# A graph-attention layer with a normalised residual: diagonal term from the split product h, x resident, units of four batches

**Trace summary.** The page is one execution under the profiler, slowest core; times in us unless marked ns, Lnnn a source line. Parts: engine busy times, 40 slices in busy tenths (PEclk is TensorE's granted clock), DMA queues, the critical chain, the costliest instruction groups (busy, mean ns, idle before and its releaser), DMA issues.

```text
span 78.2 us, 1887 instructions
## 1 busy us (share of the span) xinstructions
PE 67.7 (87%) x533; PEld 64.1 (82%) x533; DVE 66.0 (84%) x260; ACT 41.5 (53%) x94; POOL 43.3 (55%) x46
## 2 busy tenths in 40 slices
PE   3947999799999999999999999999999999993000
PEld 1307998698999999999999999999999999992000
DVE  1069998764499999999999999999999999999910
ACT  0330607867606193737556473939383735887740
POOL 6300599509699494866758494949395760600000
PEclk9999999999999999999999999999999999999955
DMA  1998106650003104545525282826303030333252
GB/s 19 196 297 242 17 0 193 184 159 8 0 0 102 36 0 137 139 137 135 168 100 172 96 245 71 226 85 191 125 9 134 0 134 16 118 134 134 100 203 99
DMA packets 9574, 8.92 MB, mean 114 GB/s; under 512 B 864, under 2 KB 9440, under 8 KB 9568
## 3 DMA queue, kind: packets, MB, share of 16 engines
q1 hardware_dynamic: 8592, 8.39, 35.1%
q10 hardware_dynamic: 976, 0.46, 2.6%
HBM read 4.65 MB, written 4.19 MB: 113 GB/s over the span
## 4 chain that ended last, share of the span: by engine, by line
PE 78%; DVE 8%; DMA 5%; ACT 2%; issue 2%; ACTq 1%; DVEq 0%
PE ps_o L341 30%; PE ps_o L346 18%; PE ps_h L328 17%; PE ps_x L319 10%; DMA adj_sb<-in_adj_dram 5%; ACT ys L273 2%; DVE count L413 2%; DVE stats L479 1%; DVE at_lo L516 1%; DVE neg_logit L453 1%; DVE neg_max L456 1%; DVE h_lo L462 1%; ACT at_hi L287 1%; PE ps_a L357 1%; DVE ts L471 1%
## 5 line engine op out<-in xcount | busy, mean ns | idle before, releaser
L220 POOL TENSOR_TENSOR zs<-xt,diag_row 128x512 f32<-128x512 f32 x16 | 20.4, 1278 | 17.6 <-PE ps_o L346 14.9
L213 POOL TENSOR_TENSOR xb<-xs,bias_sb 128x512 f32 (+1 forms) x16 | 21.2, 1332 | 0.3 <-DMA bias_sb<-in_L_gnn_bias_dram 0.3
L341 PE MATMUL ps_o<-h_hi,at_hi 128*128 128x256 f32 x64 | 19.3, 302 | 0.2 <-DVE at_lo L516 0.2
L328 PE MATMUL ps_h<-w_sb,xt 128*128 128x128 f32 x128 | 17.8, 285 | 0.4 <-DVE h_lo L462 0.4
L341 PE MATMUL ps_o<-h_hi,at_lo 128*128 128x256 f32 x64 | 18.2, 284 | 0.0
L341 PE MATMUL ps_o<-h_lo,at_hi 128*128 128x256 f32 x64 | 18.1, 283 | 0.0
L328 PEld LDWEIGHTS ps_h<-w_sb,xt 128*128 128x128 f32 x128 | 16.6, 200 | 0.8 <-issue 0.6
L346 PE MATMUL ps_o<-w_diff,zs 128*128 128x128 f32 x128 | 16.9, 275 | 0.0
L273 ACT ACTIVATE ys<-ts,shift,rstd 128x128 f32<-128x128 f32 x38 | 16.1, 482 | 0.0
L264 ACT ACTIVATE std<-mv,eps_col 128x4 f32<-128x4 f32 x16 | 4.8, 297 | 21.2 <-DVE mv L490 21.2
L346 PEld LDWEIGHTS ps_o<-w_diff,zs 128*128 128x128 f32 x128 | 15.7, 192 | 0.0
(11 more groups left out here) (66 smaller groups left out, 47.1 us busy)
## 6 DMA issues: line engine op xcount, KB each, us to landing
xs<-in_x_dram SPq DMA_DIRECT2D x15, 256.0 KB, 2.9
out_dram<-ys SPq DMA_DIRECT2D x15, 256.0 KB, 2.2
xs<-in_x_dram ACTq DMA_DIRECT2D x1, 256.0 KB, 4.3
adj_sb<-in_adj_dram SPq DMA_DIRECT2D x1, 256.0 KB, 3.7
out_dram<-ys SPq DMA_DIRECT2D x2, 128.0 KB, 1.8
w_sb<-in_L_gnn_W_dram ACTq DMA_DIRECT2D x1, 128.0 KB, 6.1
bias_sb<-in_L_gnn_bias_dram ACTq DMA_DIRECT2D x1, 64.0 KB, 6.4
e_col<-in_L_gnn_e_dram ACTq DMA_DIRECT2D x1, 0.5 KB, 4.7
```

The source lines that it names most:

```text
L213: pool.tensor_tensor(xb[:, g, :, :, :].rearrange("p b t f -> p (b t) f"), xs[k][:, :, :, :].rearrange("p b t f -> p (b t) f"), bias_sb[:, ...
L220: pool.tensor_tensor(zs[k % 2][:, :, :, :].rearrange("p b t n -> p b (t n)"), xt[k][:, :, :, :].rearrange("p b t n -> p b (t n)"), diag_ro ...
L328: ins = pe.matmul(ps_h[k % 2][:, t, b, :], xt[k][:, b, t, :], w_sb[:, 1, :], start=True, stop=True)
L341: pe.matmul(ps_o[k % 2][:, t, :, :], a[:, s, t, :], h[k][:, s, :, :], start=(t == 0 and s == 0 and n == 0), stop=False, skip_group_check=True)
```

**Old kernel.**

| | before |
|---|---|
| median of 3 runs | 80.19 us (79.77 to 80.78) |
| span of the profiled execution | 78.2 us |
| TensorE (PE) busy | 67.7 us, 87% |
| TensorE weight loads (PEld) busy | 64.1 us, 82% |
| VectorE (DVE) busy | 66.0 us, 84% |
| ScalarE (ACT) busy | 41.5 us, 53% |
| GpSimd (POOL) busy | 43.3 us, 55% |
| between 28 and 44 us of the span, busy | PE 16.00, DVE 16.00, ACT 9.95, POOL 11.36 us |
| granted TensorE clock, 0 to 72 us | 1.00 of full speed |
| TensorE share of the chain that ended last | 78% |
| from issue to landing, 256 KB of x / of the output | 2.9 / 2.2 us |

**Computes.**

```python
def reference(x, adj, W, e, bias):
    h0 = einsum('bnf,fg->bng', x, W[0])
    h1 = einsum('bnf,fg->bng', x, W[1])
    m = adj > 0
    idx = cumsum(m.reshape(-1)) - 1             # running number of the edge
    vals = e[0][idx].reshape(adj.shape)          # an index beyond the end takes the last value
    A = softmax(where(m, vals, -9e15), axis=1)
    M = eye(256)
    y = einsum('ij,bjg->big', A * M, h0) + einsum('ij,bjg->big', A * (1 - M), h1)
    return layernorm(x + y + bias)               # over the 128 features, eps 1e-5
```

**Modification.** The work unit becomes 128 node rows of four batches (16 units; unit u is half u % 2 of the batches of super-group u // 2). x is wholly resident and loaded ahead without waits. The product by W is made for W[0] - W[1] and W[1] at once, 256 columns wide, from f32r splits of x and W (three products). Its first half is copied out as hd, scaled by the diagonal of A, and added to x plus bias on GpSimd (res); it no longer goes through ps_o. Mixing has 512 columns per product. Batches lie in pairs, interleaved by feature, so that one bn_stats call gives the statistics of two rows as its two halves; bn_aggr is gone. Deviation, inverse and shift are made once for two units; the shift moves to GpSimd. ScalarE normalises three of four rows, VectorE one. Off-edge terms and the scaling of owner move to ScalarE. Loops are unrolled. Lines removed are left out where the kernel above shows them.

```diff
+    GB = 4
+    S = B // GB
+    U = S * T
     C = GB * F
     E = e.shape[1]
     CAP = 200
+    AHEAD = 3
+    RAW = 4
+    RH, RD, RE, RT, RX, RY = 8, 8, 8, 4, 8, 4
...
+        xs = [sb(f"xs{s}", [P, GB, T, F]) for s in range(S)]
+        xt_hi = [sb(f"xt_hi{k}", [P, GB, P], f32r) for k in range(2)]
+        xt_lo = [sb(f"xt_lo{k}", [P, GB, P], f32r) for k in range(2)]
+        h_hi = [sb(f"h_hi{k}", [P, 2, F, 2], f32r) for k in range(RH)]
+        h_lo = [sb(f"h_lo{k}", [P, 2, F, 2], f32r) for k in range(RH)]
+        hd = [sb(f"hd{k}", [P, GB, F]) for k in range(RD)]
+        xb = [sb(f"xb{k}", [P, GB, F]) for k in range(RX)]
+        res = [sb(f"res{k}", [P, 2, F, 2]) for k in range(RE)]
+        ts = [sb(f"ts{k}", [P, 2, F, 2]) for k in range(RT)]
+        ys = [sb(f"ys{k}", [P, GB, T, F]) for k in range(RY)]
...
+        ps_x = [ps(f"ps_x{k}", [P, GB, P]) for k in range(2)]
+        ps_h = [ps(f"ps_h{k}", [P, GB, 2, F]) for k in range(2)]
+        ps_o = [ps(f"ps_o{k}", [P, C]) for k in range(2)]
...
+        groups = [(2 * s, 2 * s + 2) for s in range(S - 1)] + [(U - 2, U - 1), (U - 1, U)]
+        group_of = {u: g for g, (a, b) in enumerate(groups) for u in range(a, b)}
+        ROWS_ACT = 3
...
+            sp.dma_start(xs[0][:, :, 0, :], x_v[0][:, :, 0, :]).then_inc(x_in[0], 16)
+            sp.dma_start(xs[0][:, :, 1, :], x_v[0][:, :, 1, :]).then_inc(x_in[S], 16)
+            for s in range(1, S):
+                sp.dma_start(xs[s][:, :, :, :], x_v[s]).then_inc(x_in[s], 16)
...
-            pool.tensor_tensor(w_diff[:, :], w_sb[:, 0, :], w_sb[:, 1, :], ALU.subtract).then_inc(w_diff_ok, 1)
-            def add_bias(g, k, rounds):
-                pool.wait_ge(x_in[k], rounds * 16 + 16)
-                pool.tensor_tensor(xb[:, g, :, :, :].rearrange("p b t f -> p (b t) f"),
-                                   xs[k][:, :, :, :].rearrange("p b t f -> p (b t) f"),
-                                   bias_sb[:, :, :].broadcast_to([P, GB * T, F]), ALU.add).then_inc(biased, 1)
-            def scale_by_diagonal(g, k):
-                pool.wait_ge(xt_ready, g + 1)
-                wait_count(pool, mixed, g - 1)
-                pool.tensor_tensor(zs[k % 2][:, :, :, :].rearrange("p b t n -> p b (t n)"),
-                                   xt[k][:, :, :, :].rearrange("p b t n -> p b (t n)"),
-                                   diag_row[:, :, :].rearrange("p t n -> p (t n)").unsqueeze(1).broadcast_to([P, GB, T * P]),
-                                   ALU.mult).then_inc(z_ready, 1)
+            pool.tensor_tensor(w_sb[:, 0, :], w_sb[:, 0, :], w_sb[:, 1, :], ALU.subtract).then_inc(w_diff_ok, 1)
+            def add_bias(u):
+                pool.wait_ge(x_sem(u), 16)
+                wait_count(pool, res_ok, u - RX + 1)
+                pool.tensor_tensor(xb[u % RX][:, :, :], xs[u // T][:, :, u % T, :],
+                                   bias_sb[:, :, :].broadcast_to([P, GB, F]), ALU.add).then_inc(biased, 1)
+            def scale_by_diagonal(u):
+                pool.wait_ge(diag_ok, 1)
+                pool.wait_ge(hd_ok, u + 1)
+                pool.tensor_scalar(hd[u % RD][:, :, :], hd[u % RD][:, :, :], diag[:, u % T:u % T + 1], 1.0,
+                                   ALU.mult, ALU.mult).then_inc(scaled, 1)
+            def residual(u):
+                pool.wait_ge(biased, u + 1)
+                if u < RAW:
+                    pool.wait_ge(scaled, u + 1)
+                pool.wait_ge(hd_ok, u + 1)
+                wait_count(pool, summed, u - RE + 1)
+                pool.tensor_tensor(res[u % RE][:, :, :, :].rearrange("p q f b -> p q b f"),
+                                   hd[u % RD][:, :, :].rearrange("p (q b) f -> p q b f", b=2),
+                                   xb[u % RX][:, :, :].rearrange("p (q b) f -> p q b f", b=2),
+                                   ALU.add).then_inc(res_ok, 1)
+            def shifts(g):
+                a, b = groups[g]
+                pool.wait_ge(bn_done, b)
+                pool.tensor_scalar(neg_mean[:, a:b, :, :], stats[:, a:b, :, :, 1], -1.0, 1.0,
+                                   ALU.mult, ALU.mult).then_inc(neg_mean_ok, 1)
+                pool.wait_ge(neg_mean_ok, g + 1)
+                pool.wait_ge(rstd_ok, g + 1)
+                pool.tensor_tensor(shift[:, a:b, :, :], neg_mean[:, a:b, :, :], rstd[:, a:b, :, :],
+                                   ALU.mult).then_inc(shift_ok, 1)
...
+            for u in range(2):
+                add_bias(u)
+            pool.wait_ge(off_edge_ok, 1)
+            pool.wait_ge(late_ok, 1)
+            pool.tensor_tensor(rest[:, :], late[:, :], off_edge[:, :], ALU.add).then_inc(rest_ok, 1)
+            for u in range(2, RAW + 2):
+                add_bias(u)
+            for u in range(RAW):
+                scale_by_diagonal(u)
+                residual(u)
+            for k in range(RAW, U + AHEAD + 2):
+                m = k - AHEAD
+                if k < U:
+                    residual(k)
+                if m >= 2 and m % 2 == 0 and m <= U - 2:
+                    shifts(m // 2 - 1)
+                if k + 2 < U:
+                    add_bias(k + 2)
+                if m == U - 1:
+                    shifts(len(groups) - 2)
...
+            def copy_xt_hi(u):
+                act.wait_ge(xt_done, u + 1)
+                wait_count(act, h_done, u - 1)
+                act.activation(xt_hi[u % 2][:, :, :], ps_x[u % 2][:, :, :], ACT.Copy).then_inc(xt_hi_ok, 1)
+            def copy_h_hi(u):
+                wait_count(act, mixed, T * ((u - RH) // T) + T)
+                act.activation(h_hi[u % RH][:, :, :, :].rearrange("p q f b -> p q b f"),
+                               ps_h[u % 2][:, :, 1, :].rearrange("p (q b) f -> p q b f", b=2),
+                               ACT.Copy).then_inc(h_hi_ok, 1)
+            def copy_hd(u):
+                act.wait_ge(h_done, u + 1)
+                wait_count(act, res_ok, u - RD + 1)
+                if u < RAW:
+                    act.activation(hd[u % RD][:, :, :], ps_h[u % 2][:, :, 0, :], ACT.Copy).then_inc(hd_ok, 1)
+                else:
+                    act.wait_ge(diag_ok, 1)
+                    act.activation(hd[u % RD][:, :, :], ps_h[u % 2][:, :, 0, :], ACT.Copy,
+                                   scale=diag[:, u % T:u % T + 1]).then_inc(hd_ok, 1)
+            def deviation(g):
+                a, b = groups[g]
+                act.wait_ge(bn_done, b)
+                act.activation(std[:, a:b, :, :], stats[:, a:b, :, :, 2], ACT.Sqrt,
+                               bias=eps_col[:, :], scale=1.0 / F).then_inc(std_ok, 1)
+            def normalise(u):
+                act.wait_ge(shift_ok, group_of[u] + 1)
+                if u // T >= RY:
+                    act.wait_ge(y_stored[u // T - RY], 16)
+                for b in range(ROWS_ACT):
+                    q, j = b // 2, b % 2
+                    ins = act.activation(ys[u // T % RY][:, b, u % T, :], ts[u % RT][:, q, :, j], ACT.Identity,
+                                         bias=shift[:, u, q, j:j + 1], scale=rstd[:, u, q, j:j + 1])
                 ins.then_inc(normed_s, 1)
+            act.wait_ge(w_diff_ok, 1)
+            act.activation(w_hi[:, :, :], w_sb[:, :, :], ACT.Copy).then_inc(w_hi_ok, 1)
+            copy_xt_hi(0)
+            act.wait_ge(mask_ok, 1)
+            act.activation(off_edge[:, :], mask[:, :], ACT.Copy, bias=NEG, scale=-NEG).then_inc(off_edge_ok, 1)
+            copy_xt_hi(1)
+            act.wait_ge(e_hi_ok, 1)
+            act.wait_ge(e_lo_ok, 1)
+            act.wait_ge(want_ok, 1)
+            act.activation(owner_hi[:, :], owner_ps, ACT.Copy, scale=e_hi[:, :].bitcast(fp32)).then_inc(owner_ok, 1)
+            act.activation(owner_lo[:, :], owner_ps, ACT.Copy, scale=e_lo[:, :]).then_inc(owner_ok, 1)
+            copy_hd(0)
+            copy_h_hi(0)
+            copy_xt_hi(2)
+            copy_hd(1)
+            copy_h_hi(1)
+            copy_xt_hi(3)
             act.wait_ge(max_ok, 1)
             for t in range(T):
                 act.activation(ex[:, t, :], neg_logit[:, t, :], ACT.Exp, bias=neg_max[:, t:t + 1], scale=-1.0,
                                accum_out=rowsum[:, t:t + 1]).then_inc(exp_ok, 1)
...
+            for k in range(AHEAD, U + AHEAD + 3):
+                m = k - AHEAD
+                if k + 1 < U:
+                    copy_xt_hi(k + 1)
+                if k < U:
+                    copy_hd(k)
+                    copy_h_hi(k)
+                if m % 2 == 1 and m < U - 1:
+                    deviation(m // 2)
+                if m == U - 2:
+                    deviation(len(groups) - 2)
+                if m == U - 1:
+                    deviation(len(groups) - 1)
+                if 0 <= m - 2 < U:
+                    normalise(m - 2)
...
+            def transposes(u):
+                pe.wait_ge(x_sem(u), 16)
+                wait_count(pe, xt_lo_ok, u - 1)
                 for b in range(GB):
```

(179 more changed lines are left out.)

254 lines of the change are left out of this document (65 added, 189 removed).

**After the run.** Slower: a run takes 20.6% more time than it did.

The changed kernel took 97.17 us in the median of 4 runs (96.03 to 98.42), beside 80.38 us (79.77 to 80.78) for the kernel before: a ratio of 1.206, with a 95% interval of 1.190 to 1.222. The profiled execution (97.67 us, span 95.9 us) is one of the two slower ones of the four (96.03, 96.67, 97.67, 98.42 us), and the ratio compares fast executions alone.

The account below looks back on a forecast made before the run. TensorE bounded the kernel before; its freed time would meet a new ScalarE chain with GpSimd's shift. 80.2 + 1.7 (steady steps) + 2 (start) + 1 (GpSimd) - 3.6 (mixings) = 81.3 us; predicted 81.2, range 76 to 86.

Parts of the forecast that it names:

- what TensorE saves: Steady loop on TensorE: without the diagonal's 0.89 us and with h as twelve split products, 3.32 us a unit instead of 3.66.
- the 3.65 to 3.95 us a unit for ScalarE: Steady loop: ScalarE's chain with GpSimd's residual and shift takes 7.9, perhaps 7.3 us per pair of units, holding up TensorE.
- 12 x 3.8 + 1 = 46.6: Twelve steady steps at the 3.8 us a unit taken for ScalarE's chain, plus 1 us for GpSimd's work before the first shift.
- the start: Before the first mixing: splits of W, x and h between adjacency-chain steps on VectorE and ScalarE add 2 us.
- the tail as before: After the last mixing: the time stays about equal.
- 3.6 us saved outside the steady steps: The four mixings outside the twelve steady steps each save the diagonal's 0.89 us, 3.6 us in all.
- GpSimd's backlog: Four scalings and four residuals, up to 1.28 us each, precede GpSimd's first shift and hold ScalarE: 1 us.
- The way to the other side: ScalarE runs far enough ahead and GpSimd's shifts come early: 3.3 to 3.4 us a unit, about 77 us in all.

**Why the kernel became slower, and why the prediction was wrong.**

The forecast was 81.2 us, in a range of 76 to 86, with 0.43 for slower by over 2%. That side was the likeliest, but 97.17 us is far outside the range.

**The main cause of the 17 us.** In the changed kernel ScalarE takes its instructions in order, and twice in every two units the next one needs something that another engine makes only after a copy that ScalarE has just finished. The square root needs statistics that VectorE takes behind the split of h, which needs the h_hi copy (2.2 us of waiting). The normalisation needs a shift that GpSimd makes behind the residual, which needs the hd copy (1.4 us). The copy of the next x stands behind both, and with it TensorE's next products. With the square root taken one iteration later, the shift ahead of the residual and the normalisation one unit further behind (and twice the buffers for ts), and every operation kept, the kernel took 81.77 us instead of 97.17, and two units took 6.56 us instead of 9.53.

The clock is no part of it. TensorE's granted clock was 0.58 between 38 and 42 us, after TensorE had stood idle for 2.7 us, and 1.00 from 42 to 80 us; VectorE's additions of the residual lie 5.26 us apart there (39.02 and 44.28 us) and just as far apart later (48.56 and 53.81 us).

The trace shows the queue as such. Transposed x of one unit lay ready at 46.24 + 0.60 = 46.84 us, and ScalarE's copy of it started at 51.51 us, although ScalarE stood idle for 2.2 us in between:

```profile
46.24 0.60 PE L338 MATMUL ps_x<-ident,xs 128*128 128x128 f32 x4
```

The Trainium skill, "Perfetto Trace Analysis", section "Sequencer Loop", says that an instruction is pushed into its engine's queue and then waits there for its semaphores. This trace agrees: the copy, which was ready to run, started 4.7 us later, behind two other copies, a square root that was not ready for 2.2 us, and three rows.

**Right: what TensorE saves.** The forecast had 3.32 us a unit for TensorE without the diagonal products, with the split product of h at 1.44 us. The trace has 1.38 us for it and 0.44 for the transposes. With nearly all of ScalarE's waits removed the kernel came down to 3.28 us a unit, about that, with TensorE busy 17.5 of 18 us. VectorE was busy 17.8 of the same 18 us, which the forecast did not look at.

**Wrong: the 3.65 to 3.95 us a unit for ScalarE.** This is the step that failed, and it is a missing term. The forecast saw ScalarE as the limit and added up one chain for two units: six rows, five copies, one square root, and, beside the sixth copy, residual and shift on GpSimd: 7.3 to 7.9 us. It put the wait for the statistics at nothing, without a reason. The measured time of two units is ScalarE's work of 5.9 us, 1.4 us of waiting for the shift and 2.2 us for the statistics, together 9.5 us. The wait for the shift, which the forecast had, came out near its size (1.28 + 0.5 less a copy of 0.6, so 1.2 us); the one it left out is the larger. The 2.2 us come from a line that the forecast read but did not walk through, VectorE's order of split, residual and statistics. With the statistics put ahead of the split, and nothing else changed, that wait fell to 1.1 us and the kernel to 90.92 us. The page before already showed the wait, 21.2 us in all; it was harmless only while TensorE had work beside it. The twelve steps from the first to the thirteenth addition of the residual took 56.8 us (25.08 to 81.88), where the forecast had 12 x 3.8 + 1 = 46.6: this is 10.2 us of the 15.9 by which its sum of 81.3 us missed.

**Wrong in size: the start.** The splits of W, x and h between the steps of the adjacency chain were forecast to cost 2 us; the start cost 5.4 us (first mixing at 23.42 instead of 18.02 us). Nearly half is one more matter of order. TensorE does the transposes of the first two units before the two small count products that the serial adjacency chain needs. The second x tile landed at 8.0 us, so the count products started at 8.98 us, though the counts were there at about 5.6 us. With the count products put first the first mixing started at 21.01 us. The rest was not taken apart by a run. The trace shows one piece of it: the two products that pick out the diagonal stand on VectorE ahead of the last split before the mixing, and took 2.23 us beside GpSimd instead of 0.49 (last section).

**Wrong: the tail as before, and 3.6 us saved outside the steady steps.** The forecast left the tail equal and took 0.89 us off each of four mixings. The tail after the last mixing grew from 7.2 to 9.8 us; VectorE adds the last unit's residual only at 87.60 us, 1.5 us after its mixing ended, and ScalarE then has nine rows in a line (3.60 us from 89.38 us). And the last mixings do not follow each other at TensorE's pace, but at that of VectorE, which adds a residual every 2.0 us there (83.57, 85.59, 87.60), beside 2.33 us per mixing with the diagonal in it before. That is 0.3 us less for each instead of 0.89, so most of the 3.6 us was not there.

**Right but too small: GpSimd's backlog.** One microsecond was allowed for the four scalings and residuals that stand ahead of the first shift on GpSimd. ScalarE's first wait for a shift is 3.3 us in the trace, the later ones 1.4: about 2 us for the backlog.

**The way to the other side.** The forecast named 3.3 to 3.4 us a unit and about 77 us if ScalarE ran far enough ahead. The rate was reached (3.28 us) with the waits removed, but start and tail kept that kernel at 81.77 us, and at 79.86 us with count products and statistics moved forward as well.

**What to carry to other kernels.**

For every pair of engines that feed each other inside one iteration, walk both instruction streams in order and write down what each wait stands behind; an engine's load per iteration does not give the time when such waits form a circle (here ScalarE was busy 5.9 of 9.5 us). Whatever goes out to another engine and comes back should be used an iteration later than it is made: here that, with one small operation put ahead of a large one, was worth 15 us of 97 with no operation removed. In a prologue, put the small steps of the serial chain ahead of bulk work that waits for a transfer; here the main work began 2.4 us earlier for it.

**What the runs showed of the hardware that was not expected.**

VectorE's operations on data in SBUF can be held up for as long as one of GpSimd's runs. In the run that put the statistics ahead of the split of h and the shift ahead of the residual, the timeline has:

```profile
50.95 1.31 POOL L192 TENSOR_TENSOR xb<-xs,bias_sb 128x512 f32<-128x512 f32 x1
...
51.30 1.05 DVE L444 TENSOR_SCALAR ys<-ts,stats,rstd 128x128 f32<-128x128 f32 x1
```

VectorE's row takes 0.34 us in the median of this kernel; here it takes 1.05 us and ends at 52.35 us, just after GpSimd's operation (52.26 us). In the changed kernel's prologue it is the same with the masking of the counts and the two products that pick out the diagonal:

```profile
10.64 1.70 DVE L464 SCALAR_TENSOR_TENSOR local<-count,mask 128x512 bf16<-128x512 f32 x1
...
19.79 2.23 DVE L493 TENSOR_TENSOR diag_m<-ex,ident 128x128 f32<-128x128 f32 x2
```

The first line is the masking of the counts, the second the two products. Beside them GpSimd added the bias, from 10.38 to 13.47 us and from 16.79 to 21.88 us. Before the change, with GpSimd idle, the same two took 0.69 and 0.49 us. The Trainium skill, "SBUF — State Buffer", section "SBUF: two separate sides", calls the pair of ports that VectorE and GpSimd share "an exclusive lock, not a bandwidth split", held for the whole instruction. The traces agree: the row and the two products end 0.09 and 0.14 us after the operations of GpSimd beside them, and at the masking both sides were held in turn: it ended 0.55 us after GpSimd's first addition (11.79 us), and GpSimd's second took 1.72 us instead of 1.30. Not every operation of VectorE is held: xt_lo, which reads one of its inputs from PSUM, took its usual 0.68 us at 52.27 us in the kernel of the first timeline, with GpSimd's residual running from 52.25 us.
